# A recurrence with integer turns, one squaring instruction for both parts, and norms taken for four items together

## The edit

The rounding to whole turns is done by a write of 32-bit integers in ScalarE's multiplication, and VectorE's subtraction of the constant is gone. Sine and cosine scans lie in one tile of 2048 columns, so that one instruction squares both; GpSimd's copies of the last column are one for two. The sums of squares of four items are collected in 16 rows of one PSUM tile, with one logarithm and one exponential for the four. The reciprocal norms are spread to 128 rows by two more matmuls for each item, into the ring of two PSUM buffers that the projections use. VectorE multiplies y by the gate as soon as the item is contracted, and by the norm later (two items at the end of each of the steps 19, 20, 35, 36, 51 and 52, four items after the last step). The output projections begin at step 39 and not at 35, and each layer norm ends four steps after its projection.

```diff
 def out_step(s):
-    j, q = divmod(s - 35, 4)
+    j, q = divmod(s - 39, 4)
     return (j, q) if 0 <= j < 7 else (None, None)
+
+def spread_norms(s):
+    g, q = divmod(s - 19, 16)
+    return (4 * g + 2 * q, 4 * g + 2 * q + 1) if 0 <= g < 3 and q < 2 else ()
...
 # TensorE
+    def spread_norm(it):
+        P = take("rs", it, "v_y", it + 1)
+        te.wait_ge(S["a_rn"], it // 4 + 1)
+        for x in range(2):
+            ins = te.matmul(P[:, x * 512:(x + 1) * 512],
+                            m["rexp"][:, it % 4 * 128:(it % 4 + 1) * 128],
+                            m["rn"][:, x * 512:(x + 1) * 512], start=True, stop=True)
+        ins.then_inc(S["p_rs"], 1)
...
     contract(NS - 1)
     project_out(7, take("out", 7, "v_mul", 8))
+    for i in range(12, 16):
+        spread_norm(i)
...
 # VectorE
-    def turns(s):
-        v.wait_ge(S["a_u"], s + 1)
-        f = m[f"frac{s % 2}"][:]
-        step.up(v.tensor_scalar(out=f, in0=f, scalar1=MAGIC, scalar2=None,
-                                op0=ALU.subtract))
-        return step.n
...
-        v.scalar_tensor_tensor(out=f, in0=m[f"xv{it % 2}"][:], scalar=thd[:, th:th + 1], in1=f,
-                               op0=ALU.mult, op1=ALU.subtract).then_inc(S["v_frac"], 1)
+        v.scalar_tensor_tensor(out=f, in0=m[f"xv{it % 2}"][:], scalar=thd[:, th:th + 1],
+                               in1=f.bitcast(I32), op0=ALU.mult,
+                               op1=ALU.subtract).then_inc(S["v_frac"], 1)
...
-    def finish_y(it):
-        v.tensor_tensor(gr[:], m[f"gate{it % 2}"][:], m["rn"][:], ALU.mult)
-        v.tensor_tensor(y_of(K, h, c), PY, gr[:], ALU.mult).then_inc(S["v_y"], 1)
+    def gated(it):
+        v.tensor_tensor(y_of(K, h, c), PY, m[f"gate{it % 2}"][:], ALU.mult).then_inc(
+            S["v_y0"], 1)
+
+    def normed(it):
+        y = y_of(K, it // 8, it % 8)
+        v.wait_ge(S["v_y0"], it + 1)
+        v.wait_ge(S["p_rs"], it + 1)
+        v.tensor_tensor(y, ring_ps(K, "rs", it), y, ALU.mult).then_inc(S["v_y"], 1)
...
+    gated(NI - 1)
+    moments(6)
+    normalize(6)
     gate_out(7, ring_ps(K, "out", 7))
-    finish_y(NI - 1)
+    for i in range(12, 16):
+        normed(i)
...
 # ScalarE
-        a.activation(m[f"frac{s % 2}"][:], m[f"xv{it % 2}"][:], AF.Identity,
-                     bias=m["magic"][:, 0:1], scale=m["thd"][:, th:th + 1])
+        a.activation(m[f"frac{s % 2}"][:].bitcast(I32), m[f"xv{it % 2}"][:], AF.Identity,
+                     bias=0.0, scale=m["thd"][:, th:th + 1]).then_inc(S["a_u"], 1)
...
-        for r in range(2):
-            ins = a.activation(m[f"sq{r}{k}"][:], m[f"cs{r}{k}"][:], AF.Square, bias=0.0,
-                               scale=1.0)
+        a.activation(m[f"sq{k}"][:], m[f"cs{k}"][:], AF.Square, bias=0.0,
+                     scale=1.0).then_inc(S["a_sq"], 1)
...
-        if mm == 1 and it > 0:
-            free = scale_of(it - 1, free)
+        if s % 16 == 1 and s > 1:
+            free = norms(s // 16 - 1, free)
...
     squares(NS - 1)
-    free = scale_of(NI - 1, free)
+    free = norms(3, free)
+    free = sums(6, free)
+    inv_std(6)
     free = sums(7, free)
```

More of the change, by code:

```diff
@@ L9 @@
 U32 = mybir.dt.uint32
+I32 = mybir.dt.int32
 U16 = mybir.dt.uint16
@@ L20 @@
 NP = NT // 2
-MAGIC = float(np.float32(1.5 * 2 ** 23))
 LN2 = float(np.log(2.0))
@@ L81, in host_consts @@
     c["c_kexp"] = kex.reshape(64, 8 * 128)
[L82 to L85, removed]
+    sel = np.zeros((128, 96), BF16NP)
+    spread = np.zeros((16, 4, 128), BF16NP)
+    for i in range(4):
+        for r in range(128):
+            sel[r, i * 16 + i * 4 + r // 32] = 1
+            spread[i * 4 + r // 32, i, r] = 1
+    for g in range(2):
+        for j in range(16):
+            sel[16 * g + j, 64 + g * 16 + j] = 1
+            sel[32 + 16 * g + j, 64 + g * 16 + j] = 1
+    c["c_msel"] = sel
+    c["c_rexp"] = spread.reshape(16, 512)
     return c
@@ L222, in plan_memory @@
     for nm, shape, dt in (("pw_bf", (32, T), BF16), ("d2", (64, T), BF16),
-                          ("kexp", (64, 1024), BF16), ("bones", (128, 128), BF16),
+                          ("kexp", (64, 1024), BF16), ("msel", (128, 96), BF16), ("rexp", (16, 512), BF16),
                           ("wyb", (128, 1024), BF16), ("wz0", (128, 1536), BF16),
@@ L227, in plan_memory @@
                           ("bconv", (128, 16), F32), ("halfpi", (128, 1), F32),
-                          ("magic", (128, 1), F32), ("sqd", (128, D), F32)):
+                          ("sqd", (128, D), F32)):
         tile(nm, shape, dt)
@@ L302, in plan_recurrence @@
                              ("cn", 2, (128, W), BF16), ("vr", 2, (128, W), BF16),
-                             ("cs0", 2, (128, W), BF16), ("cs1", 2, (128, W), BF16),
-                             ("sq0", 2, (128, W), BF16), ("sq1", 2, (128, W), BF16),
+                             ("cs", 2, (128, 2 * W), BF16), ("sq", 2, (128, 2 * W), BF16),
                              ("carr", 0, (128, 64), F32), ("lst1", 0, (128, 128), F32),
-                             ("rn", 0, (128, W), BF16), ("gr", 0, (128, W), BF16),
+                             ("rn", 0, (16, W), BF16),
                              ("yh", 0, (128, 8 * W), BF16), ("wout", 0, (128, 8 * D), BF16),
@@ L405, in front_gpsimd @@
     for nm, out in (("c_identity", m["ident"][:]), ("c_kexp", m["kexp"][:]),
-                    ("c_bones", m["bones"][:]), ("l0_theta_r", m["thd"][:]),
+                    ("c_msel", m["msel"][:]), ("c_rexp", m["rexp"][:]), ("l0_theta_r", m["thd"][:]),
                     ("l0_bconv_r", m["bconv"][:]), ("l0_wy", wy_f),
@@ L426, in front_vector @@
     v.memset(m["epst"][:], 1e-5)
-    v.memset(m["magic"][:], MAGIC)
     v.memset(m["halfpi"][:], float(np.pi / 2))
@@ L512, in front_vector @@
     v.wait_ge(step.sem, step.n)
-    v.wait_ge(S["d_small"], 16 * 15)
+    v.wait_ge(S["d_small"], 16 * 16)
     for r in (0, 32):
@@ L683, in front_scalar @@
             gate(p - 1)
-    a.wait_ge(S["d_small"], 16 * 15)
+    a.wait_ge(S["d_small"], 16 * 16)
     a.activation(dv3[:, 0:3], dv3[:, 0:3], AF.Exp, bias=0.0, scale=1.0).then_inc(
@@ L728, in front_tensor @@
               stop=True).then_inc(S["p_mark"], 1)
-    te.wait_ge(S["d_small"], 16 * 15)
+    te.wait_ge(S["d_small"], 16 * 16)
     for b in range(2):
@@ L755 @@
     "a_zr", "a_xv", "a_gate", "a_u", "a_abs", "a_cos", "a_sq", "a_lm", "a_rn", "a_sm", "a_r1",
-    "v_pp", "v_frac", "v_val0", "v_val1", "v_scan0", "v_scan1", "v_gr",
+    "p_rs",
+    "v_pp", "v_frac", "v_val0", "v_val1", "v_scan0", "v_scan1", "v_y0",
     "v_y", "v_mul", "v_add", "v_mom", "v_nrm",
@@ L782, in psum_ring @@
             users.append(("bc", it + 1))
+        users += [("rs", i) for i in spread_norms(s)]
         j, q = out_step(s)
@@ L786, in psum_ring @@
     users.append(("out", 7))
+    users += [("rs", i) for i in range(12, 16)]
     return {u: n % 2 for n, u in enumerate(users)}
@@ L849, in rec_sync @@
             load_x(0)
+        if q == 0 and j > 0:
+            turn(j - 1)
+            load_x(j)
         if q == 0:
             store(j)
-        if q == 2:
-            turn(j)
-            load_x(j + 1)
+    turn(6)
+    load_x(7)
     store(7)
@@ L897, in rec_gpsimd @@
         if s < 32:
-            for r in range(2):
[L899 to L902, removed]
+            gp.wait_ge(S["v_scan1"], s + 1)
+            gp.tensor_copy(m["carr"][:, 2 * s:2 * s + 2],
+                           bass.AP(m[f"cs{s % 2}"], W - 1, [[2 * W, 128], [W, 2]])).then_inc(
+                               S["g_carry"], 1)
         if kind is not None:
@@ L959, in contract @@
         it, mm = divmod(s, 4)
-        h, c = divmod(it, 8)
+        g, i = divmod(it, 4)
         k = s % 2
-        if mm == 0:
-            if it > 0:
-                te.wait_ge(S["a_lm"], it)
+        if s % 16 == 0:
+            if g > 0:
+                te.wait_ge(S["a_lm"], g)
             for x in range(2):
-                a = h * W + x * 512
-                te.matmul(PM[:, x * 512:(x + 1) * 512], m["kexp"][:, c * 128:(c + 1) * 128],
+                a = g // 2 * W + x * 512
+                te.matmul(PM[0:16, x * 512:(x + 1) * 512],
+                          m["msel"][0:64, 64 + g % 2 * 16:80 + g % 2 * 16],
                           m["d2"][:, a:a + 512], start=True, stop=False)
@@ L971, in contract @@
             for x in range(2):
[L972 to L975, removed]
+                ins = te.matmul(PM[0:16, x * 512:(x + 1) * 512],
+                                m["msel"][:, i * 16:(i + 1) * 16],
+                                m[f"sq{k}"][:, r * W + x * 512:r * W + (x + 1) * 512],
+                                start=False, stop=(s % 16 == 15 and r == 1))
+        if s % 16 == 15:
             ins.then_inc(S["p_msq"], 1)
         if mm == 0 and it > 0:
-            te.wait_ge(S["v_y"], it)
+            te.wait_ge(S["v_y0"], it)
         for r in range(2):
@@ L982, in contract @@
```

(92 more changed lines are left out.)

## What the kernel has to compute

```python
z = x @ W_in                                   # then a causal convolution of 4 taps
x_val, x_gate = z[..., :D].reshape(B, L, K, H), silu(z[..., D:2 * D])
x5 = x_val[..., None]
phi = x5 * theta                               # theta: 4 values for each channel
poly = w[0] + w[1] * x5 - w[2] * square(x5)
re_m, im_m = poly * cos(phi), poly * sin(phi)
...
cs = cumsum([p_w * re_m, p_w * im_m, p_w], axis=1)
num_re, num_im, den = split(cs, 3)
re, im = num_re / max(den, 1e-4), num_im / max(den, 1e-4)
mean_sq = (sum(square(re)) + sum(square(im))) / (2 * H * M)   # over the 128 values of a head
rsq = rsqrt(mean_sq + 1e-5)
y = (re * rsq) @ W_re + (im * rsq) @ W_im      # for each head
s = (y * x_gate) @ W_out
```

## Baseline

| | |
|---|---|
| time, median of 3 runs | 2200.67 us (2194.94 to 2349.16) |
| the profiled execution: its time | 2195.42 us |
| the profiled execution: its span | 2193.9 us (slowest core, core 4) |
| TensorE busy | 1607.3 us, 73% of the span |
| VectorE busy | 1357.4 us, 62% |
| ScalarE busy | 1249.4 us, 57% |
| chain that ended last | TensorE 50%, VectorE 18%, ScalarE 15%, issue 13% |
| from 250 to 500 us | TensorE 155.80, VectorE 212.65, ScalarE 196.55 us busy |
| from 500 to 600 us | TensorE 62.28, VectorE 94.47, ScalarE 88.61 us busy |
| from 760 to 900 us | TensorE 83.22, VectorE 123.41, ScalarE 109.91 us busy |

### Profiler output for the unedited kernel

One profiled execution on the slowest core, in us unless ns is written; L12 is line 12 of the kernel. 1 busy time (PEld: TensorE's weight loads), 2 busy tenths in 40 slices (PEclk: granted clock), 3 DMA queues, 4 the chain that ended last, 5 costly groups with the idle time before them and its releaser, 6 DMA issues.

```text
span 2193.9 us, 25140 instructions; the slowest of 8 cores (2187.4 to 2193.9 us)
## 1 busy us (share of the span) xinstructions
PE 1607.3 (73%) x7445; PEld 636.9 (29%) x7445; DVE 1357.4 (62%) x1795; ACT 1249.4 (57%) x1449; POOL 183.6 (8%) x246
## 2 busy tenths in 40 slices
PE   0067457666666656469999999999878888887885
PEld 0022122222222212124444444333543222222222
DVE  8789579999988888863433103884653433333653
ACT  1475179898988788751111113442536777777782
POOL 1000032333300000000000000000220000000000
PEclk9988787878877877688999999999859999998998
DMA  7452230101023212174551201211321010011233
GB/s 173 101 129 49 38 53 15 29 15 29 15 46 66 48 39 44 26 202 76 88 100 34 49 1 15 30 25 20 49 42 18 10 15 11 11 32 32 86 97 106
DMA packets 103708, 113.17 MB, mean 52 GB/s; under 512 B 80276, under 2 KB 80564, under 8 KB 101496
## 3 DMA queue, kind: packets, MB, share of 16 engines
q1 hardware_dynamic: 91192, 70.87, 13.0%
q0 software_dynamic: 12384, 40.69, 11.9%
HBM read 115.78 MB, written 16.81 MB: 60 GB/s over the span
## 4 chain that ended last, share of the span: by engine, by line
PE 50%; DVE 18%; ACT 15%; issue 13%; DMA 2%; DVEq 1%; ACTq 0%; SPq 0%; POOL 0%; POOLq 0%
PE PS L1385 10%; PE PS L1401 5%; PE PS L1597 5%; PE PS L2041 4%; DVE cs L1085 4%; PE PS L2088 4%; PE PS L2063 3%; PE PS L1566 3%; PE PS L993 3%; ACT pt L2293 2%; PE PS L942 2%; PE PS L930 2%; PE PS L981 2%; DVE frac L1062 1%; ACT wgu L2293 1%
## 5 line engine op out<-in xcount | busy, mean ns | idle before, releaser
L1385 PE MATMUL PS<-xn_fm,wgu 128*128 128x512 bf16 x1024 | 222.5, 381 | 0.0
L972 PE MATMUL PS<-sq,bones 128*128 128x512 bf16 x256 | 92.9, 501 | 132.1 <-ACT sq L1237 131.9
L1085 DVE TENSOR_TENSOR_SCAN cs<-vr,carr 128x1024 bf16<-128x1024 bf16 x64 | 147.5, 2336 | 0.0
L930 PE MATMUL PS<-xn_fm,wz 128*128 128x512 bf16 x512 | 127.5, 406 | 27.0 <-SPq L2346 24.7
L1481 ACT ACTIVATE rl<-PS 128x1024 bf16<-128x1024 f32 x32 | 32.8, 1025 | 199.0 <-PE PS L1385 199.0
L2293 ACT ACTIVATE wgu<-PS,negb 128x1024 bf16<-128x1024 f32 (+2 forms) x128 | 122.4, 985 | 41.4 <-PE PS L2063 41.3
L2293 ACT ACTIVATE pt<-PS,negb 128x1024 bf16<-128x1024 f32 (+2 forms) x128 | 121.4, 978 | 38.9 <-PE PS L2063 38.8
L1085 DVE TENSOR_TENSOR_SCAN cs<-vr 128x1024 bf16<-128x1024 bf16 x64 | 143.5, 2274 | 0.0
L2041 PE MATMUL PS<-RQ,wgu 128*128 128x512 bf16 x512 | 133.3, 408 | 8.2 <-DVE RV L2237 8.2
L1385 PEld LDWEIGHTS PS<-xn_fm,wgu 128*128 128x128 bf16 x1024 | 100.4, 98 | 121.6 <-issue 1.9
L1237 ACT ACTIVATE sq<-cs 128x1024 bf16<-128x1024 bf16 x128 | 127.7, 1045 | 5.4 <-DVE cs L1085 4.9
(11 more groups left out here) (306 smaller groups left out, 3267.9 us busy)
## 6 DMA issues: line engine op xcount, KB each, us to landing
wz<-l_wz POOLq DMA_DIRECT2D x32, 384.0 KB, 4.7
xt<-x SPq DMA_DIRECT2D x8, 1024.0 KB, 6.6
wgu<-l_wgu POOLq DMA_DIRECT2D x8, 1024.0 KB, 11.8
wgu<-l_wproj POOLq DMA_DIRECT2D x32, 256.0 KB, 4.2
RQ<-x SPq DMA_DIRECT2D x16, 512.0 KB, 5.5
out<-RQ SPq DMA_DIRECT2D x16, 512.0 KB, 3.7
xres<-x SPq DMA_DIRECT2D x10, 512.0 KB, 5.5
x<-sgt SPq DMA_DIRECT2D x10, 512.0 KB, 2.7
```

What stands on the lines that cost most here:

```text
L930: ins = te.matmul(P[:, s * 512:(s + 1) * 512], wz[:, dc * 128:(dc + 1) * 128], m["xn_fm"][:, a:a + 512], start=(dc == 0), stop=(dc == 7))
L972: ins = te.matmul(PM[:, x * 512:(x + 1) * 512], m["bones"][:], m[f"sq{r}{k}"][:, x * 512:(x + 1) * 512], start=False, stop=(mm == 3 and r ...
L1085: v.tensor_tensor_scan(m[f"cs{r}{s % 2}"][:], vr[:], vr[:], init, ALU.add, ALU.bypass).then_inc(S[f"v_scan{r}"], 1)
L1385: ins = te.matmul(PS[:, bb + f * 512:bb + (f + 1) * 512], w[:, dc * 512 + f * 128:dc * 512 + (f + 1) * 128], X[:, dc * T + tt * 512:dc * T ...
```

## On the chip

Run time went down by 1.4%.

The kernel after takes 2167.52 us (median of 4 runs, 2164.12 to 2173.89) beside 2200.43 us for the kernel before (median of 4 runs); the ratio is 0.9861, with a 95% interval of 0.9834 to 0.9888. One run of the kernel before, at 2349.16 us, fell in a slower state of the chip and is left out of the ratio. The change is faster by 1.1 to 1.7%.

The account below looks back on a forecast made before the run. VectorE was taken to set the recurrence's pace; -38 (subtractions) + 6 (split finish) - 14 (waits) + 8 (longer end) = -38 us, from 2200.67 to 2163 us, range 2138 to 2187 us.

Parts of the forecast that it names:

- VectorE sets the pace of the recurrence: Recurrence, 500 to 600 us: VectorE is busy 94.47 of 100 us; ScalarE waits 74.4 us in all for its fractions.
- The subtractions, counted as 38 us: VectorE in the recurrence: 64 subtractions of 687 ns go, counted at 0.6 us each, 38 us saved.
- The regrouped norms: Recurrence: half of VectorE's 27.7 us waits for ScalarE go, 14 us; split finish passes of 16 items add 6 us.
- three quarters of them gone: ScalarE: three quarters of logarithms, exponentials and table loads go; loads alone were 18.0 us for 14 items, mostly in idle time.
- The end longer by 8 us: Before the second half's projections: sums, item 6's layer norm and four norming passes replace one finish, 8 us more.
- The danger: In each of 64 steps VectorE's fused operation pays a second pass: 82 us more; slower by over 2%: 0.05.

## Looking back

### Why the prediction was right, and where its terms were not

The main cause of the gain is the removal of VectorE's 64 subtractions of 687 ns. With them put back alone in the changed kernel it took 2201.7 us, ratio 1.0026 to the kernel before; with the integer turns alone the kernel before took 2170.26 us, ratio 0.9900; the whole change has 0.9861. The forecast was 2163 us, the result is 2167.52 us. Both runs also switched ScalarE's multiplication between 1225 and 1133 ns, which was not tried alone; 92 ns in 64 steps are at most 5.9 us.

**VectorE sets the pace of the recurrence: right.** In the changed kernel ScalarE waits 64.2 us for VectorE's fractions between 250 and 900 us, and putting 0.6 us for each step back on VectorE lengthened the first half from 265.2 to 285.0 us, 0.62 us for each of its 32 steps.

**The subtractions, counted as 38 us: near, at 35 us, and only with the rest of the change.** Between the changed kernel and the one with the subtractions put back lie 2.0 us ahead of the first scan, 19.8 us in the first half, as counted, and 13.3 us in the second, less than counted: 35 us. In the kernel before, the same removal shortened these stretches by 2.0, 15.6 and 10.8 us, 28 us in all; in the first half VectorE then waited 8.5 us and not 4.6 us for ScalarE's norm, a wait that the regrouping takes away. In the second half an output projection ends in every fourth step from step 39 on. VectorE's wait for its matmuls is 16.2 us in the changed kernel and 11.2 us with the subtraction back: where TensorE's projection comes last, a faster VectorE waits longer. That is read from the waits and was not tried by itself.

The rows of these waits, VectorE, core 7, second half, with the subtraction put back in the changed kernel:

```profile
L1108 DVE TENSOR_TENSOR vr<-pp,cn 128x1024 bf16<-128x1024 bf16 x31 | 21.2, 682 | 6.3 <-ACT cn L1266 5.5 <-issue 0.4
L1087 DVE TENSOR_SCALAR frac<-frac 128x1024 f32<-128x1024 f32 x30 | 20.6, 687 | 0.9 <-ACT frac L1250 0.9
...
L1147 DVE TENSOR_TENSOR sgt<-PS,g 128x1024 f32<-128x1024 f32 x6 | 7.3, 1224 | 11.2 <-PE PS L1023 11.2
```

**The regrouped norms: 14 us of waits gone and 6 us of passes added, 8 us net. The net came out, by luck.** With the subtractions in both kernels the rest of the change saved 10.5 us in the first half and cost 2.6 us in the second, 7.9 us net. In the first half the reason holds: VectorE's waits for cosine, rounded angle and norm fell from 8.5 + 2.1 + 4.6 us to 3.4 + 0.6 us and none, and the table loads around the norms from 14 to 2. In the second half, on core 7, these waits stayed at some 7 us (4.2 + 2.2 + 0.6 us in the kernel before, 6.3 + 0.9 us in the other), and the half lost 2.6 us although one projection less falls into it.

The rows of these waits, VectorE, core 0, first half, with the subtraction put back in the changed kernel:

```profile
L1087 DVE TENSOR_SCALAR frac<-frac 128x1024 f32<-128x1024 f32 x32 | 21.9, 685 | 0.6 <-ACT frac L1250 0.6
...
L1108 DVE TENSOR_TENSOR vr<-pp,cn 128x1024 bf16<-128x1024 bf16 x32 | 21.5, 672 | 3.4 <-ACT cn L1266 3.4
```

Two things were overlooked in the second half. One is that the small logarithm and exponential of the layer norm used to follow the norms of an item and shared their table. Now that they stand in other steps than the norms, they need loads of their own, so the second half has 15 table loads after beside 16 before, where the prediction had three quarters of them gone; what these loads cost in time no run shows. The other is the loads of x, below.

Groups by line, ScalarE, core 4, table loads of the second half: first before, then after.

```profile
L1246 ACT ACT_TABLE_LOAD x8 | 10.3, 1283 | 0.1
L1222 ACT ACT_TABLE_LOAD x8 | 10.3, 1283 | 0.4 <-issue 0.3
```

```profile
L1249 ACT ACT_TABLE_LOAD x7 | 9.0, 1283 | 0.1
...
L1292 ACT ACT_TABLE_LOAD x6 | 7.7, 1283 | 0.1
...
L1271 ACT ACT_TABLE_LOAD x2 | 2.6, 1283 | 0.0
```

**Not foreseen: the loads of x come late.** On the queue of SyncE each load of x stands behind the transposing transfer of the item before. The change moved the layer norm that this transfer waits for to the step in which x is already needed. A load takes 4.6 us to land (median, core 4), and VectorE stood waiting for it. Timeline, core 4, the load of x for item 6 and the residual sum that reads it: first before, where the load is issued some 20 us ahead, then after, where it is issued behind layer norm and transposing transfer, 3.9 us ahead, and the sum waits 1.46 us for it.

```profile
873.37 0.53 SPq L831 DMA_DIRECT2D xres<-x  x1
...
894.14 1.22 DVE L1116 TENSOR_TENSOR sgt<-sgt,xres 128x1024 f32<-128x1024 f32 x1 [0.17 <-DVE sgt L1112]
```

```profile
891.31 0.78 DVE L1159 TENSOR_SCALAR g<-sgt,lst 128x1024 bf16<-128x1024 f32 x1
...
892.23 1.23 SPq L857 DMA_TRANSPOSE xn_fm<-g  x1
...
893.55 0.53 SPq L847 DMA_DIRECT2D xres<-x  x1
...
897.46 1.23 DVE L1142 TENSOR_TENSOR sgt<-sgt,xres 128x1024 f32<-128x1024 f32 x1 [1.46 <-DMA xres<-x]
```

With the loads issued right behind the store of the item before, and nothing else changed, the kernel took 2154.42 us; the second half went from 331.0 to 323.5 us and the stretch behind the last scan from 70.2 to 67.1 us. This is the term that the prediction lacked: the change alters the order of SyncE's queue, and the sum had nothing for it.

**The end longer by 8 us: right in kind, 10.6 us in size.** From the last scan to the first product of the second half's projections it takes 29.0 us after and 18.8 us before on core 4, 10.2 us more (10.6 us is the median of the cores for the whole stretch). Of this, 3.1 us are the late load of item 7: that much went when the loads were issued earlier. The four norming passes take 4.9 us (910.23 to 915.17 us) where the finish took 2.2 us. The rest, some 4.5 us, is the work on item 6 (product, residual sum and layer norm) that now stands ahead of them in VectorE's order behind the last scan; item 7's product starts 12.5 us behind that scan and not 7.7 us. This is read from the trace and was not tried by itself.

**The danger, a fused operation slowed by its integer operand: it did not come.** The operation takes 1276 ns with integers and 1277 ns with floats. The Trainium skill, VectorE: DVE Perf Modes, section Specifications, says that VectorE computes in fp32 and that integer operands are converted. That section gives no time for the conversion; the trace shows none.

The measured terms, 35 us for the subtractions and 7.9 us for the regrouping less 10.7 us at the end, give some 32 us beside the 38 us of the forecast and the 33 us of the result. That the 8 us for the regrouping came out was luck, because two errors cancelled: it was set too low (without the late loads it would bring about 10.5 - 2.6 + 7.5 = 15 us in the two halves, an estimate across two kernels), and the late loads, 7.5 us there and 3.1 us at the end, were not in the sum.

### What to carry to other kernels

Where one engine is busy for nearly the whole of a pipelined loop, an instruction taken from it pays its full length in the steps where nothing else ends last, and less in the steps that end on another engine's chain (here one and the same removal brought 19.8 us in one half and 13.3 us in the other); count the two kinds of steps apart. When a change shifts work to a later step, go through every queue in program order, the DMA queue too: a load that stands behind a transfer moves with what that transfer waits for. Work grouped to save table loads saves few if other functions of the same table were riding along (here 16 before and 15 after in the second half).

### What was not expected of the hardware

ScalarE's multiplication for the turns went from 1225 to 1133 ns, 92 ns less for each of 64, when the bias became an immediate zero instead of a column in memory (its output also became integers, at the same width). The Trainium skill, ScalarE: Activation LUTs, section What ACT_TABLE_LOAD costs, states that each such pointer operand adds about 93 ns. The trace agrees: 92 ns here, and 95 ns between the cosine, whose bias is a column (1148 ns), and the sine, whose bias is immediate (1053 ns). So nothing is left over for the integer write; no run changed the bias or the write alone.

One instruction squares 2048 columns in 1901 ns where two of 1024 took 1045 ns each. But two in a row overlap: a pair shows as 1.99 to 2.00 us in the timeline before. The single instruction saves only about 0.1 us for each step. Kernel before, core 4, timeline:

```profile
874.57 1.99 ACT L1237 ACTIVATE sq<-cs 128x1024 bf16<-128x1024 bf16 x2
```
